# Attention softmax: one ScalarE instruction per head, out of PSUM, with bias and sum output

### Which function is being tuned?

```python
scale = 1.0 / np.sqrt(HD + R).astype(np.float32)
scores = (jnp.einsum('bhqd,bkhd->bhqk', q_nope, k_nope) + jnp.einsum('bhqr,bkr->bhqk', q_rope, k_rope)) * scale
...
scores = jnp.where(good[:, None, :, :], scores, NEG)
attn = jax.nn.softmax(scores, axis=-1)
out = jnp.einsum('bhqk,bkhd->bqhd', attn, v).reshape(b, lq, H * HD)
return out @ W_o
```

### What does the change do?

The softmax scale moves into the factors of the scores (U and the rotary keys), once at the start. VectorE takes the maximum and negates it. ScalarE then runs 16 exponentials per tile, one a head, straight from PSUM, with the negated maximum as bias and the sum as a second output. VectorE's subtraction and sum over the tile are gone; the reciprocal and the multiply stay.

```diff
--- before.py
+++ after.py
@@ -31,6 +31,7 @@
 KVC, QC = 64, 96
 LOOKBACK = 8
 NEG = -1e30
+A_SCALE = float(1.0 / np.sqrt(np.float32(128 + 64)))
 EPS = 1e-5
 I1 = 704
 C1 = 88
@@ -215,6 +216,7 @@
         sc = take(TB * H * SK).rearrange("p (t h s) -> p t h s", t=TB, h=H)
         PT = take(TB * 8 * P).rearrange("p (t r q) -> p t r q", t=TB, r=8)
         smax = take(TB * H).rearrange("p (t h) -> p t h", t=TB)
+        nmax = take(TB * H).rearrange("p (t h) -> p t h", t=TB)
         ssum = take(TB * H).rearrange("p (t h) -> p t h", t=TB)
         raw_up = take(J1 * D)
 
@@ -946,7 +948,9 @@
 
             evac(ctxT[:, :, :].rearrange("p k s -> p (k s)"), nxt())
             evac(kvc, nxt()[:, 0:B * SK])
-            evac(kab.rearrange("p m b s -> p (m b s)"), nxt())
+            act.wait_ge(on("w_mm"), k[0] + 1)
+            fn(kab.rearrange("p m b s -> p (m b s)"), nxt(), ACT.Copy, scale=A_SCALE).then_inc(on("w_ev"), 1)
+            k[0] += 1
             for h4 in range(4):
                 evac(wuqT[:, 4 * h4:4 * h4 + 4, :].rearrange("p h c -> p (h c)"), nxt()[:, 0:4 * QC])
             for h4 in range(4):
@@ -957,7 +961,8 @@
                 for i in range(2):
                     h = 2 * h2 + i
                     act.wait_ge(on("w_mm"), k[0] + 1)
-                    ins = cp(U[:, :, h * SK:(h + 1) * SK], nxt()[0:QC, i * 256:(i + 1) * 256].rearrange("p (b s) -> p b s", b=B))
+                    ins = fn(U[:, :, h * SK:(h + 1) * SK], nxt()[0:QC, i * 256:(i + 1) * 256].rearrange("p (b s) -> p b s", b=B),
+                             ACT.Copy, scale=A_SCALE)
                 ins.then_inc(on("w_ev"), 1)
                 k[0] += 1
             for f in range(2):
@@ -981,8 +986,12 @@
                 cp(qcT, bank(1)[0:QC, 0:S]).then_inc(on("a_qc"), 1)
 
             def softmax(b, t):
-                act.wait_ge(on("a_sub"), b * TB + (t + 1))
-                fn(sc[:, t], sc[:, t], ACT.Exp, scale=float(1.0 / np.sqrt(np.float32(HD + R)))).then_inc(on("a_exp"), 1)
+                act.wait_ge(on("a_mx"), b * TB + (t + 1))
+                s = bank(4 + 2 * t, 2).rearrange("p (h s) -> p h s", h=H)
+                for h in range(H):
+                    ins = fn(sc[:, t, h, :], s[:, h, :], ACT.Exp, bias=nmax[:, t, h:h + 1],
+                             accum_out=ssum[:, t, h:h + 1])
+                ins.then_inc(on("a_exp"), 1)
 
             def turned_probs(b, t):
                 act.wait_ge(on("a_PTp"), b * TB + (t + 2))
@@ -1288,12 +1297,10 @@
                     v.wait_ge(on("a_PTp"), b * TB + 1)
                     s = bank(4 + 2 * t, 2).rearrange("p (h s) -> p h s", h=H)
                     link(v.tensor_reduce(smax[:, t], s, AX.X, ALU.max))
-                    tt(sc[:, t], s, smax[:, t].unsqueeze(2).broadcast_to([P, H, SK]), ALU.subtract
-                       ).then_inc(on("a_sub"), 1)
+                    ts(nmax[:, t], smax[:, t], -1.0, None, ALU.mult).then_inc(on("a_mx"), 1)
                 for t in range(TB):
                     n = b * TB + t
                     v.wait_ge(on("a_exp"), b * TB + (t + 1))
-                    link(v.tensor_reduce(ssum[:, t], sc[:, t], AX.X, ALU.add))
                     link(v.reciprocal(ssum[:, t], ssum[:, t]))
                     tt(sc[:, t], sc[:, t], ssum[:, t].unsqueeze(2).broadcast_to([P, H, SK]), ALU.mult
                        ).then_inc(on("a_p"), 1)
@@ -1327,7 +1334,7 @@
             tt(wsc[0:C1, 1, :], wsc[0:C1, 1, :], cnt_1[:, :], ALU.mult).then_inc(on("wsc"), 1)
 
             with v.Fori(0, B - 1) as b:
-                ch.enter(b, TB * 3 + 3)
+                ch.enter(b, TB * 2 + 3)
                 attend(b, True)
             ch.leave(B - 1)
             attend(B - 1, False)
```

### Where does the old version spend its time?

One profiled execution on the slowest core, in us unless ns is written; L12 is line 12 of the kernel. 1 busy time (PEld: TensorE's weight loads), 2 busy tenths in 40 slices (PEclk: granted clock), 3 DMA queues, 4 the chain that ended last, 5 costly groups with the idle time before them and its releaser, 6 DMA issues.

```text
span 523.4 us, 7234 instructions
## 1 busy us (share of the span) xinstructions
PE 378.2 (72%) x2511; PEld 267.3 (51%) x2511; DVE 326.9 (62%) x641; ACT 148.9 (28%) x276; POOL 167.3 (32%) x131
## 2 busy tenths in 40 slices
PE   3569966490989896726446779999599757766867
PEld 2545634380677675513324556777456534533545
DVE  3951996999786868799989776555623322222232
ACT  2353321100121207343423422444232312113120
POOL 6748299999900000140313012111231101110000
PEclk9998996786899998975655556999979987978899
DMA  8992001100000000199800001000039999999942
GB/s 195 244 267 50 1 0 22 46 0 1 0 0 0 0 2 0 51 247 243 212 1 1 0 2 40 21 20 0 17 108 253 227 229 246 245 245 227 230 129 80
DMA packets 59970, 51.06 MB, mean 98 GB/s; under 512 B 6321, under 2 KB 57937, under 8 KB 59729
## 3 DMA queue, kind: packets, MB, share of 16 engines
q1 hardware_dynamic: 58337, 47.17, 37.1%
q0 software_dynamic: 1616, 3.68, 2.8%
HBM read 48.73 MB, written 2.10 MB: 97 GB/s over the span
## 4 chain that ended last, share of the span: by engine, by line
PE 37%; DVE 24%; SPq 16%; issue 11%; DMA 7%; ACT 4%; DVEq 1%
SPq L359 9%; SPq L362 5%; DMA arena<-in_L_xattn_W_o 5%; PE PS L875 4%; PE PS L834 4%; DVE arena L1259 4%; PE PS L860 3%; PE PS L637 3%; PE PS L624 3%; PE PS L681 2%; PE PS L675 2%; PE PS L903 2%; DMA arena<-in_L_ffn_w_down 2%; DVE arena L1296 2%; DVE arena L1400 2%
## 5 line engine op out<-in xcount | busy, mean ns | idle before, releaser
L875 PE MATMUL PS<-arena 128*128 128x256 bf16 x432 | 58.2, 291 | 0.0
L447 POOL TENSOR_TENSOR rstd<-ve,cst 128x2 f32 (+1 forms) x12 | 9.5, 796 | 134.9 <-DVE ve L1177 134.9
L903 PE MATMUL PS<-arena 128*32 128x352 f32 x256 | 29.3, 584 | 29.9 <-issue 22.6
L875 PEld LDWEIGHTS PS<-arena 128*128 128x128 bf16 x432 | 45.4, 105 | 7.9 <-issue 0.4
L490 POOL DMA_INDIRECT arena<-xn_scratch,toki x17 | 17.9, 1052 | 86.6 <-PE PS L885 78.4
L1538 DVE TENSOR_SCALAR arena<-PS,wslot 128x256 f32<-128x256 f32 x16 | 7.7, 484 | 51.8 <-PE PS L923 51.8
L1255 DVE TENSOR_TENSOR arena<-PS,cst 128x512 f32<-128x512 f32 x32 | 21.8, 689 | 19.4 <-PE PS L624 17.2
L1259 DVE TENSOR_TENSOR arena<-arena 128x256 f32<-128x256 f32 x32 | 33.1, 1044 | 0.0
L637 PE MATMUL PS<-arena 128*128 (+1 forms) x128 | 32.6, 413 | 0.0
L903 PEld LDWEIGHTS PS<-arena 128*32 128x32 f32 x256 | 8.8, 124 | 43.0 <-issue 33.0
L624 PE MATMUL PS<-arena 96*128 96x256 f32 x128 | 29.7, 384 | 1.4 <-ACT arena L981 1.4
(11 more groups left out here) (262 smaller groups left out, 887.5 us busy)
## 6 DMA issues: line engine op xcount, KB each, us to landing
arena<-in_L_ffn_w_gate SPq DMA_DIRECT2D x32, 352.0 KB
arena<-in_L_ffn_w_up SPq DMA_DIRECT2D x32, 352.0 KB
arena<-in_L_ffn_w_down SPq DMA_DIRECT2D x32, 352.0 KB
arena<-in_L_xattn_W_o SPq DMA_DIRECT2D x1, 2048.0 KB, 24.2
x<-in_x SPq DMA_DIRECT2D x1, 1024.0 KB, 21.8
xn_scratch<-xnb SPq DMA_DIRECT2D x4, 256.0 KB, 2.1
out<-x SPq DMA_DIRECT2D x4, 256.0 KB, 2.4
arena<-in_L_xattn_W_uq SPq DMA_DIRECT2D x1, 768.0 KB, 8.3
```

The source lines that it names most:

```text
L875: ins = mm(PS[:, n * D:(n + 1) * D], DT[:, u, n * P:(n + 1) * P], ysp[:, u, q, :], start=False, stop=False, skip_group_check=True)
L903: ins = mm(bank(5)[j * CAP:(j + 1) * CAP, 0:2 * IE], bT[:, u, k, j * CAP:(j + 1) * CAP], ring_gu[:, r, k, j, :, :].rearrange("p a i -> p ( ...
```

### How long did it take before?

| | us |
|---|---|
| median of 3 runs | 526.19 (523.96 to 528.43) |
| the profiled execution | 525.51 |
| its span | 523.4 |
| PE busy | 378.2 (72%) |
| DVE (VectorE) busy | 326.9 (62%) |
| ACT (ScalarE) busy | 148.9 (28%) |
| POOL (GpSimd) busy | 167.3 (32%) |

### What happened to the run time?

The edit cost 1.1% of the run time.

| | before | changed |
|---|---|---|
| median | 524.03 us (519.54 to 528.43, 10 runs) | 529.97 us (526.93 to 547.71, 10 runs) |
| ratio | | 1.0111, 95% interval 1.0067 to 1.0155 |
| profiled execution, its span | 525.51, 523.4 us | 531.23, 529.4 us |

A forecast was written before the change was run, and what follows sets the result against it. In attention, limits alternate: TensorE's rotary products and the softmax chain in middle batches, VectorE in the first, ScalarE loaded in the last. Middle +3.4, first -2.8, last +4.5 give +5.1 us; predicted 531.5 us, range 523 to 540.

The forecast's parts named there:

- A head at 0.33 us: ScalarE in attention: an exponential of 64 elements near 0.22 us plus 0.11 us for storing its sum, 5.3 us a tile.
- A middle batch loses 1.7 us: Attention, middle batch: both tiles' exponentials with the latent copy between end later, so reciprocal and multiply end at 179.4, not 177.7.
- The same loss in both middle batches: Attention, both middle batches: the 1.7 us loss was counted twice, +3.4 us in the sum.
- The first batch gives back 2.8 us: Attention, first batch: VectorE, its multiplies stretched to 4.48 us by GpSimd, is the limit; its shorter chain saves 2.8 us.
- The last batch loses 4.5 us: Attention, last batch: ScalarE also evacuates turned weights; 8.5 us more work against about 4 us of slack costs 4.5 us.
- Later stages pass the loss on: Stages after attention: they should pass on the attention stage's change, +5.1 us in sum.
- The strongest case for the other side: ScalarE's exponentials overlap, sum nearly free, 0.2 us a head: middle batches gain 1 us each, the first 2.8; 522 us.

### Why the time came out close to the forecast, and what in it was wrong

The change moves the sum of the softmax to ScalarE as a second output of 16 small exponentials per tile, and makes the kernel 1.1% slower (529.97 us after 524.03). The main cause is the reading of ScalarE's accumulator behind every exponential; the new negation on VectorE has a share in the first two batches. With the sum alone put back on VectorE and the 16 exponentials with their bias left as they are, the kernel took 523.55 us where the changed one took 530.29 on the same chip, and the attention stage 126.8 us where it takes 133.5 (131.9 in a second trace), against 126.1 before. The last batch shows it without the negation: it was 3.0 us longer, and still 2.9 us longer with the negation taken into the reduction. The reads cost ScalarE 0.09 us a head, 1.4 us a tile, and that is what exceeds the slack: a tile holds its queue for 4.6 us with them and 3.2 without.

The forecast was 531.5 us, 1.0% over a base of 526.19. Its direction and size came out, but as a sum of errors of both signs, and that is in part luck: the first batch's 2.8 us did not come and the second batch lost 0.5 to 2.2 us more than was said, the third and the last together 2.7 us less, and the base was 2.2 us above the later median of 524.03.

- **A head at 0.33 us** was a little too much: 0.29 us. The forecast had 0.22 us for the exponential, its latency, and 0.11 for storing the sum, which no row showed. Back to back the exponentials follow each other at 0.20 us and the read adds 0.09. The Trainium skill ("ScalarE: Activation LUTs", section "What ACT_TABLE_LOAD costs") gives 280 ns plus 0.833 ns an element for an instruction with its bias in memory, and an overlap of about 93 ns where they follow each other, by estimate 333 ns for 64 elements and 240 ns apart. The traces have 310 ns for the first one and 200 ns as the distance, so they differ from the page here, and the measurement decides. A row of small instructions is costed by its distance.
- **A middle batch loses 1.7 us**: the third lost 0.54 us. The forecast followed the chain of both tiles' exponentials, the latent copy between them (the next batch's projection, copied by ScalarE) and VectorE's multiply. That chain holds; with 0.29 in place of 0.33 us for 2 x 16 heads the forecast's own sum is 1.3 us less, 0.4 us.
- **The same loss in both middle batches**: the second was not like the third. It lost 3.9 us in one trace and 2.2 in the other. TensorE waited 2.74 us for the latent copy behind the exponentials, the granted clock fell to 0.50, and sixteen products took 6.95 us in place of 3.72 (5.41 us in the second trace). With the wait filled by ten matmuls whose result is not used, the products were back at 3.72 us and the batch was 1.96 us shorter than in the first trace and 0.26 than in the second. The other 1.9 us of loss stayed: there the negation of 1.97 us held up the first tile's exponentials, and the long row came behind it. With the reads away and a negation of 1.74 us the batch lost nothing. The forecast had seen neither the wait nor the clock.
- **The first batch gives back 2.8 us**: it gave back nothing (54.69 us after 54.73). This is the step that failed. The negation of 16 numbers was put at 0.2 us, and it is 0.17 in the later batches, but 2.87 us beside GpSimd's work, the work that the same step named as the stretcher of VectorE's multiplies. With the negation taken into the reduction the first batch did give back 2.1 us. The rows show a second thing, that beside GpSimd an earlier start was not an earlier end. The second tile's multiply started at 98.95 us in place of 99.84 and ended at 103.80 in place of 103.82; what set that end was not tested. The Trainium skill ("SBUF — State Buffer", section "Who interferes with whom") says that a VectorE `tensor_scalar` can take the port pair shared with GpSimd, whereupon one blocks for the other's whole instruction, and that `tensor_reduce` never contends. The trace agrees: the negation ended at 93.77 us, with GpSimd's instruction (93.73), while the reductions next to it kept their 1.2 us.
- **The last batch loses 4.5 us**: 3.0 us. The mechanism was right, ScalarE also copies turned weights there and is the limit; 1.3 of the 1.5 us of error is again the 0.33.
- **Later stages pass the loss on**: the sum at the end of attention was 5.1 us by the forecast and 7.4 and 5.9 in the traces, and the span grew by 6.0 us in the first. From ScalarE's table load behind the attention stage to the end, seven traces of five kernels took 308.5 to 314.7 us, so a single trace cannot show the passing on to better than that. The medians do: 530.29 and 523.55 us, 6.7 us apart, for the changed kernel and the one with the sum back on VectorE.

The strongest case for the other side was a sum that is nearly free, at 0.2 us a head and 522 us. The sum is not free, and 0.20 us a head is what the kernel without the sum output has. Its ratio to before is 1.0034, not faster. That this is because VectorE keeps its sum and the negation is still there is argued and was not run; its first batch took 54.91 us, where it was 54.73 before.

How the costs overlap is settled only in part. Taking the reads away saved 6.7 us of attention and taking the negation away 4.8, more together than the 7.4 that were lost (against the second trace of the changed kernel 5.2 and 3.3, of 5.9). Either one removes the fall of the clock behind the 2.74 us wait, which accounts for at most 2.0 us of that; the rest stays open. Both at once were not run.

### What carries over to other kernels?

Moving work from a busy engine to one that is idle 70% of the time pays only where the moved piece fits into the slack of its place in the queue. Cost it by the distance between starts, count the accumulator read as an instruction, and look at what stands behind it in the same queue. An instruction of 16 numbers is not free beside GpSimd's work (2.87 us where it takes 0.17 alone): cost it by what that stage's rows show, or put it into an instruction that is there already. A wait ahead of TensorE can cost as much again in its clock (2.74 us of wait, then 3.2 us more for the products), though only what exceeds the waits behind it reaches the end of the stage (2.0 us in one trace, 0.3 us for 1.7 in the other).

### What was not expected of the hardware?

- The second output of an activation is an instruction of its own in the trace, ACTIVATION_READ_ACCUMULATOR, 128 of them; it adds 0.09 us to a distance of 0.20.
- A negation of 128x16 numbers took 0.17, 0.41, 0.70, 1.97 or 2.87 us by what GpSimd did beside it, and all but the 0.17 ended 0.03 to 0.04 us after an instruction of GpSimd; the same negation as part of the reduction added nothing to be seen (1.23 us, as before).
- After waits of 2.74 and 3.30 us the granted clock fell; in the third batch of the kernel without the sum output it stayed at 1.00 behind a wait of 1.82 us. The kernel before has such a fall too: in its first batch, behind a wait of 3.46 us, eight transposes took 1.97 us at a granted clock of 0.50, where 1.09 is the time at full clock. The Trainium skill ("TensorE: Matmul & The Clock Gate", section "HAM oscillation — how this bites in real kernels") tells of the same sequence, a wait for operands (there for transfers) and then products at half clock; the trace agrees, with 6.95 us for products of 3.72. Two traces with the same wait of 2.74 us had it last differently (6.95 and 5.41 us).
